# Attention with a feed-forward block: products before the projection in the odd slots of a head

**Profile.** One profiled execution on the slowest core, in us unless ns is written; L12 is line 12 of the kernel. 1 busy time (PEld: TensorE's weight loads), 2 busy tenths in 40 slices (PEclk: granted clock), 3 DMA queues, 4 the chain that ended last, 5 costly groups with the idle time before them and its releaser, 6 DMA issues.

```text
span 1888.2 us, 33380 instructions
## 1 busy us (share of the span) xinstructions
PE 1853.1 (98%) x11556; PEld 1657.6 (88%) x11556; DVE 1593.9 (84%) x2095; ACT 1261.2 (67%) x1714; POOL 1342.5 (71%) x508
## 2 busy tenths in 40 slices
PE   6979999999999999999999999999999999999998
PEld 5869888898988899888988989898998988899888
DVE  7378888888888898888888888888888888888885
ACT  6456676766667676666767666676766667676665
POOL 2447686877768687676868768687876868777685
PEclk9999999999999999999999999999999999999999
DMA  3047677776767767676776767677676767767665
GB/s 126 1 114 175 158 171 165 165 174 150 180 160 165 174 154 178 152 175 161 163 183 149 174 160 168 161 163 182 153 172 159 167 162 171 174 153 169 158 159 134
DMA packets 195927, 298.73 MB, mean 158 GB/s; under 512 B 37920, under 2 KB 57120, under 8 KB 195872
## 3 DMA queue, kind: packets, MB, share of 16 engines
q1 hardware_dynamic: 195872, 298.08, 67.4%
HBM read 12.71 MB, written 2.10 MB: 8 GB/s over the span
## 4 chain that ended last, share of the span: by engine, by line
PE 78%; SPq 6%; POOL 5%; issue 4%; DVE 4%; ACT 2%; DMA 1%; POOLq 0%; DVEq 0%; ACTq 0%
PE ps_o L412 30%; PE ps_s L403 10%; PE ps_s L404 10%; PE ps_s L405 10%; SPq L315 5%; POOL parts L1148 4%; PE ps_s L374 4%; PE ps_t L383 4%; PE ps_t L393 4%; PE ps_s L449 2%; PE ps_o L421 1%; PE ps_o L423 1%; PE ps_o L422 1%; DVE prob L1008 1%; DMA raw<-prob 1%
## 5 line engine op out<-in xcount | busy, mean ns | idle before, releaser
L1148 POOL TENSOR_TENSOR parts<-raw,parts 128x2048 fp32r<-128x2048 f32 x254 | 1175.8, 4630 | 441.8 <-ACT parts L757 441.6
L769 ACT ACTIVATE prob<-ps_s,neg_max 128x1024 f32<-128x1024 f32 x512 | 567.4, 1115 | 448.4 <-DVE neg_max L1002 448.4
L998 DVE TENSOR_REDUCE row_max<-ps_s 128x1 f32<-128x1024 f32 x512 | 613.2, 1214 | 112.3 <-PE ps_s L405 93.9
L1008 DVE STREAM_TRANSPOSE prob<-prob 128x1024 f32<-128x1024 f32 x508 | 599.6, 1218 | 59.5 <-ACT prob L769 59.1
L757 ACT CAST parts<-raw 128x2048 fp32r<-128x2048 f32 x254 | 486.3, 1914 | 101.1 <-DMA raw<-prob 100.9
L412 PE MATMUL ps_o<-parts,v_hi 128*128 128x256 f32 x4064 | 515.6, 280 | 3.4 <-POOL v_lo L1141 3.4
L412 PEld LDWEIGHTS ps_o<-parts,v_hi 128*128 128x128 f32 x4064 | 497.7, 189 | 19.6 <-POOL v_lo L1141 6.6
L403 PE MATMUL ps_s<-k_hi,q_hi 128*128 128x512 f32 x1024 | 402.6, 393 | 11.9 <-ACT prob L769 11.0
L404 PE MATMUL ps_s<-k_lo,q_hi 128*128 128x512 f32 x1024 | 400.4, 391 | 0.0
L405 PE MATMUL ps_s<-k_hi,q_lo 128*128 128x512 f32 x1024 | 400.0, 391 | 0.0
L412 PE MATMUL ps_o<-parts,v_lo 128*128 128x256 f32 x2032 | 275.5, 278 | 0.0
(11 more groups left out here) (130 smaller groups left out, 1547.9 us busy)
## 6 DMA issues: line engine op xcount, KB each, us to landing
raw<-prob SPq DMA_DIRECT2D x2032, 128.0 KB, 2.4
v_raw<-v_turned SPq DMA_DIRECT2D x244, 64.0 KB, 2.0
w_raw<-wqkv_dram SPq DMA_DIRECT2D x32, 128.0 KB, 2.5
y<-x_dram SPq DMA_DIRECT2D x4, 512.0 KB, 4.7
wo_raw<-wqkv_dram SPq DMA_DIRECT2D x16, 128.0 KB, 2.5
wo_raw<-wo_dram SPq DMA_DIRECT2D x16, 128.0 KB, 2.3
out_dram<-y SPq DMA_DIRECT2D x7, 256.0 KB, 2.8
w_raw<-w_dram SPq DMA_DIRECT2D x2, 704.0 KB, 7.5
```

The lines of the kernel that those rows point to most:

```text
L769: nc.scalar.activation(tile, logit, ACT.Exp, bias=neg_max[:, t:t + 1], scale=SCALE, accum_out=row_sum[:, t, half:half + 1]).then_inc(s_exp, 1)
L998: nc.vector.reduce_max(row_max[:, t, half:half + 1], ps_s[:, 2 * half:2 * half + 2, :].rearrange("p b n -> p (b n)"), AX_X).then_inc(s_mx, 1)
L1008: nc.vector.transpose(tile, tile).then_inc(s_xp, 1)
L1148: nc.gpsimd.tensor_tensor(half_of(0, half), moved(p, half), half_of(1, half), ALU.subtract).then_inc(s_pl, 1)
```

**Old kernel.**

| What | Value |
|---|---|
| time, median of 3 runs | 1889.65 us (1889.64 to 1889.82) |
| profiled execution, its own time | 1890.0 us |
| span of the profiled execution | 1888.2 us |
| granted TensorE clock, mean | 0.998 |
| TensorE matmul busy | 1853.1 us, 98% |
| VectorE, GpSimd, ScalarE busy | 84%, 71%, 67% |
| idle time of ScalarE before the casts at L757 | 101.1 us, of which 100.9 us ended with a DMA |
| TensorE's share of the chain that ended last | 78% |

**Task.**

```python
xn = _layernorm(x)
qkv = einsum('bsd,ed->bse', xn, Wqkv)        # 16 heads of q, k and v, 128 wide
logits = einsum('bqhd,bkhd->bhqk', q, k) * D ** (-0.5)
w = softmax(logits)
out = einsum('bhqk,bkhd->bqhd', w, v)
x = x + einsum('bse,de->bsd', out, Wout) + ffn(xn)
```

**Patch.** In odd slots the calls of the projection and of the first half of the products are exchanged. Their conditions, their waits and all other engines' programs stay as they are.

```diff
                     if t % 2:
+                        if t >= 5:
+                            product_step(h, (t - 5) // 2, 0, first)
+                        elif not first:
+                            product_step(before(h), 6 + t // 2, 0)
                         if t >= 7:
                             output_step(h, (t - 7) // 2)
                         elif not first:
                             output_step(before(h), 5 + t // 2)
-                        if t >= 5:
-                            product_step(h, (t - 5) // 2, 0, first)
-                        elif not first:
-                            product_step(before(h), 6 + t // 2, 0)
                     else:
```

**Estimate beforehand.** TensorE, busy for 98% of the span, was taken to bound the kernel. Slot 5's 0.71 us less 0.2 us gives 0.5 us per head, over 15 of 16 heads 7.5 us: 1897 us, range 1891 to 1900 us.

**Outcome.** New time over old: 1.0081, so slower.

The kernel became slower: 1905.2 us (median of 6 runs, 1903.51 to 1906.9) against 1889.67 us (6 runs, 1888.77 to 1890.42). The ratio is 1.0081, with a 95% interval of 1.007 to 1.0092: 15.5 us more.

What follows compares the result with a forecast made beforehand.

Steps and rivals of the forecast that it cites:

- The wait in slot 5: Slot 5 of a head: products cannot begin before 1019.5 us, the projection adds 0.71 us behind, 0.2 comes back; 7.5 us.
- In most odd slots they are, and the swap is neutral: six matmuls of 0.12 us each move behind 24 others.: Most odd slots on TensorE: the products' inputs are already there, so exchanging projection and products costs nothing.
- GpSimd can't move up, being held by ScalarE's cast and the DMA: GpSimd's chain: hangs on ScalarE's cast, whose idle time ends with the DMA, not the products; no size of its own.
- The other side: Rival: earlier products pull cast and GpSimd forward 0.7 us, no stall, slots 6 and 7 waits vanish; about 1887 us.

**Why the prediction was wrong.**

The main cause of the measured 15.5 us is twofold, and only one half was foreseen. A head's work is cut into 16 slots, counted from 0, and the change exchanges two calls in the odd ones. First, in slot 5 of each head TensorE reaches the products before GpSimd has written the low part of the new values, and the projection that used to fill this time now comes behind it: with the two calls exchanged in slot 5 alone the kernel took 1898.19 us, 8.3 us more than before. Second, the 24 products of every other odd slot run slower straight behind the logits: with the exchange in all odd slots but this one the kernel took 1897.68 us, 7.8 us more.

- **The wait in slot 5** (the products start no earlier, so the projection's 0.71 us is added; 0.2 us comes back in slots 6 and 7; 7.5 us over 15 heads). This held. With the exchange in slot 5 alone that slot grew by 0.66 us, slots 6 and 7 gave back 0.16, and the kernel lost 8.3 us; TensorE stood in slot 5 of all 16 heads. In the full change slot 5 grew by 0.47 us only and slots 6 and 7 gave back 0.07, so this half is (0.47 - 0.07) x 16 = 6.4 us there. TensorE arrives at slot 5's products 0.2 us later, held up in slots 1 to 4 by the slower products, while the low values are ready when they were.
- **"In most odd slots they are, and the swap is neutral: six matmuls of 0.12 us each move behind 24 others."** ("They are": the products' inputs are there.) This step failed. It took a matmul's price as fixed wherever it stands. The 24 products took 2.74 us behind the projection and take 2.83 us behind the logits, and an ordinary odd slot went from 6.17 to 6.26 us. Over five such slots, slot 15 and 16 heads that is (5 x 0.09 + 0.10) x 16 = 8.8 us, which the sum lacked; it is what took the time out of the range. TensorE's busy time grew by 9.2 us over the same 11556 matmuls.
- **GpSimd can't move up, being held by ScalarE's cast and the DMA.** This held: the first half of the values' low part was ready 29.7 us after the start of slot 1's logits both before and after (median of the heads), and ScalarE's idle time before its casts still ends with a DMA (86.7 of 86.9 us; before, 100.9 of 101.1).
- **The other side** (the products hold the cast, so starting them earlier pulls GpSimd forward, 1887 us) didn't happen, as the same numbers show.

The evidence for the missed half lay in the trace of before. The even slots have no projection, and their 24 products, straight behind 512-column matmuls, took 2.83 us wherever they didn't wait, against 2.74 us in the odd slots.

That this pace depends on what runs ahead was then isolated. With next to no wait for the new values left (the wait moved to stand just ahead of the 8 products that read the low part), the new order took 1895.73 us and the old one 1889.61 us. In this pair the old order pays a longer wait in slot 7, so the pace costs more than the 6.1 us between them. With that wait moved and 3 of the 6 projection matmuls put back ahead of the products, these took 2.74 us again, though the rest of the projection still stood ahead of the next logits. With it moved and the projection behind the first 8 products, those 8 ran at 118 ns each and the later ones settled at 113.3, and the kernel took 1887.35 us beside 1888.77 for the kernel before (ratio 0.9993, interval 0.9984 to 1.0003: no clear difference). What in TensorE holds a run at one of the two paces was not settled.

**What to carry to other kernels.**

On an engine that is busy for 98% an exchange of two blocks is not free just because the work is the same: look in the trace for the same block behind each of the two neighbours, and take its length from there. A short block that stands ahead of the first user of new data may be filling a wait; moving it away turns the wait into lost time. And a wait that is taken away pays only if the next wait on the same slower engine doesn't take it back. Here, with the order left as it was and the wait for the new values' low part moved to stand just ahead of the 8 products that read it, slot 5 became 0.26 us shorter, but slot 7, where the projection waits for GpSimd to write the low part of the output weights, became 0.28 us longer, and the kernel took 1889.61 us, the same as the 1889.85 without the edit.

**What the runs showed of the hardware.**

- The 24 products, 256-column matmuls with a weight load of its own for each, start 117.8 ns apart on average when they come straight behind 512-column matmuls, and keep that for all 24. Behind three or six matmuls of the projection they fall to 113.3 ns after about four. Behind a wait they did so too in nearly every head (in slot 5 of the kernel after, in 11 of the 12 middle heads; in the other one they stayed at 117.7). At the faster pace a matmul starts 110 ns behind its weight load, at the slower one 114 to 115 ns; at both, the weight load starts about 3.3 ns behind the start of the matmul before, so the difference lies between weight load and matmul. The granted clock was 1.00 (2.4 GHz) in the stretches compared.
- 512-column matmuls start 227 ns apart. The Trainium skill, page "TensorE: Matmul & The Clock Gate", section "Back-to-back issue gap", puts an isolated gap at the columns over 2.4 GHz plus 2.5 ns, an estimate of 109.2 ns for 256 columns and 215.8 ns for 512. The matmuls here are not isolated, as each has a weight load of its own, and this trace has neither figure: 113.3 or 117.8, and 227 ns. The measurement decides here.
